# Graph, LSTM and batch-norm kernel: another order of turns and banks, deferred statistics, batch norms by halves and from PSUM, last normalisations moved off GpSimd

### What does this kernel compute?

```python
h = relu(einsum('ts,bsh->bth', adj, x @ Wg0 + bg0))
h = relu(einsum('ts,bsh->bth', adj, h @ Wg1 + bg1))          # [64, 128, 128]
for p in range(1, 5):                                        # LSTM over windows of p positions
    nw = 128 // p
    wins = h[:, :nw * p, :].reshape(64 * nw, p, 128)
    last = lstm_last(Wih[p-1], Whh[p-1], bih[p-1], bhh[p-1], wins)
    h = h.at[:, arange(nw) * p + (p - 1), :].set(last.reshape(64, nw, 128))
x = layernorm(x + h)
agg = einsum('nm,bmd->bnd', A_hat, x).reshape(-1, 128)       # A_hat: normalised adj + I
h = relu(batchnorm(agg @ W1.T + b1, g1, be1))                # 256 channels
out = batchnorm(h @ W2.T + b2, g2, be2)                      # 128 channels
return layernorm(x + out.reshape(64, 128, 128))
```

### What was edited?

The turns alternate to the end: the two consecutive turns of stream 1 move from steps 23 and 24, in one window, to steps 20 and 21, in two windows. The early transposes take the other stream's banks from the last one down, and a step waits for a bank's copy only where it writes that bank. On VectorE, the windows' last parts aren't put behind the next turn in the last steps, and the W1 statistics of several groups come later. The first batch norm is worked out for one half of the channels at a time, and the first round of W2 products goes by halves. The second one's statistics are taken from the bank and the bias is put into the mean; ScalarE adds the bias for the last group. GpSimd's ten normalisations go to VectorE (seven) and ScalarE (three), with group 0's cut into four.

```diff
 EARLY_ROUNDS = 2
-EARLY = {(1, FIRST_P4 + 4): (0, 1), (0, FIRST_P4 + 6): (2,), (1, FIRST_P4 + 5): (3,),
-         (0, FIRST_P4 + 7): (4,), (1, FIRST_P4 + 6): (5,), (1, FIRST_P4 + 7): (6, 7)}
+EARLY = {(0, FIRST_P4 + 5): (0,), (1, FIRST_P4 + 5): (1, 2), (0, FIRST_P4 + 6): (3,),
+         (1, FIRST_P4 + 6): (4,), (0, FIRST_P4 + 7): (5,), (1, FIRST_P4 + 7): (6, 7)}
...
-def early_bank(s, k, c):
-    return 1 + c if (s, k) == (1, NSTEP - 1) else 4 * (1 - s) + c
-def turn_before(s, k):
-    return (1, k - 2) if s == 0 else (0, min(k + 1, NSTEP - 1))
-def early_before(s, k):
-    last = EARLY.get(turn_before(s, k), ()) if (s, k) != (1, NSTEP - 1) else ()
-    return max(last) + 1 if last else 0
 def turns():
     for k in range(NSTEP):
         yield 0, k
-        if k < FIRST_P4 - 1:
+        if k < FIRST_P4 - 1 or k > FIRST_P4 + 4:
             yield 1, k
         elif k >= FIRST_P4:
             yield 1, k - 1
-    yield 1, NSTEP - 1
+        if k == FIRST_P4 + 4:
+            yield 1, k
+TURNS = tuple(turns())
+def turn_before(s, k):
+    return TURNS[TURNS.index((s, k)) - 1]
+def early_bank(s, c):
+    return 4 * (1 - s) + 3 - c
...
-        BN2_DVE, BN2_ACT = (0, 2), (1, 3, 4, 5)
+        BN2_DVE, BN2_ACT = (0, 2) + tuple(range(9, G)), (1,) + tuple(range(3, 9))
         def bn2_ready(n):
-            if n in BN2_DVE:
-                return bn2_dve, BN2_DVE.index(n) + 1
-            return (bn2_act, BN2_ACT.index(n) + 1) if n in BN2_ACT else (bn2_pool, n - 5)
+            return (bn2_act, BN2_ACT.index(n) + 1) if n in BN2_ACT else (bn2_dve, GB + BN2_DVE.index(n))
...
-            pool.wait_ge(bn_ready, 2)
-            for n in range(6, G):
-                nc.gpsimd.tensor_scalar(outT[:, grp(n)], outT[:, grp(n)], bnsm[:, 6, 2:3], bnsm[:, 7, 2:3],
-                                        ALU.mult, ALU.add).then_inc(bn2_pool, 1)
...
-                if early_before(s, k):
-                    pe.wait_ge(raw_out, early_before(s, k))
+                laid = EARLY.get(turn_before(s, k), ()) if k else ()
                 hi, lo = (windows(x, p, half, i, j) for x in (h_hi, h_lo))
                 for c, gate in enumerate(gates_of(j)):
                     if k:
                         pe.wait_ge(w.gate_read, min(gates_before(s, k - 1) + c + 1, gates_before(s, k)))
+                    if 3 - c < len(laid):
+                        pe.wait_ge(raw_out, laid[3 - c] + 1)
                     last = split_products(wb(bank[4 * s + c], p), ihw(p), gate, hi, lo, True, j == 0)
                     if j == 0:
                         last.then_inc(w.gate_done, 1)
@@ -487,9 +479,8 @@
                     of, ko = turn_before(s, k)
                     if n == 0:
                         sums_ready(pe, 0)
-                    pe.wait_ge(win[of].gate_read, min(gates_before(of, ko) + early_bank(s, k, c) % 4 + 1,
-                                                      gates_before(of, ko + 1)))
-                    to_nat(n, early_bank(s, k, c))
+                    pe.wait_ge(win[of].gate_read, gates_before(of, ko) if n == 0 else gates_before(of, ko) + 4 - c)
+                    to_nat(n, early_bank(s, c))
...
+            def second_product(q, h):
+                return nc.tensor.matmul(bank[q][:, :], w2T[:, h, :], hr[:, q, h, :], start=h == 0, stop=h == HC - 1)
+            for h in range(HC):
                 for q in range(Q):
-                    if r:
-                        pe.wait_ge(w2_read, (r - 1) * Q + q + 1)
+                    pe.wait_ge(hr_ready, h * Q + q + 1)
+                    last = second_product(q, h)
+                    if h == HC - 1:
+                        last.then_inc(w2_done, 1)
+            for r in range(1, ITERS):
...
+                if q < Q - 1:
+                    pe.wait_ge(w2_read, G - Q + q + 1)
+                else:
+                    pe.wait_ge(w2_last, 1)
...
+                    if n:
+                        pe.wait_ge(*bn2_ready(n))
                     for k in range(GB):
+                        if n == 0:
+                            pe.wait_ge(bn2_dve, k + 1)
...
-            for s, k in turns():
+            for s, k in TURNS:
                 window_gates(s, k)
-                if (s, k) == (1, NSTEP - 2):
-                    normalise(0, 1)
-                elif (s, k) == (1, NSTEP - 1):
+                if (s, k) == (1, NSTEP - 1):
                     agg_out(0, 0)
                     agg_out(0, 1)
                 window_tanh(s, k)
-                if (s, k) == (1, NSTEP - 2):
+                for step in EARLY:
+                    if turn_before(*step) == (s, k):
+                        for c, n in enumerate(EARLY[step]):
+                            raw_group(n, early_bank(step[0], c))
+                if (s, k) == (0, FIRST_P4 + 6):
+                    ln_root(0, ln_var, ln_sd)
+                elif (s, k) == (1, FIRST_P4 + 6):
+                    normalise(0, 1)
+                elif (s, k) == (0, FIRST_P4 + 7):
                     normalise(0, 2)
-                for step in EARLY:
-                    if turn_before(*step) == (s, k) and step != (1, NSTEP - 1) or (
-                            (s, k) == (1, NSTEP - 2) and step == (1, NSTEP - 1)):
-                        for c, n in enumerate(EARLY[step]):
-                            raw_group(n, early_bank(*step, c))
-                if (s, k) == (1, FIRST_P4 + 5):
-                    ln_root(0, ln_var, ln_sd)
             ln_root(1, ln_var, ln_sd, 1)
...
+            bn_root(1, 0)
+            bn_root(2, 1)
+            for h in range(HC):
+                act.wait_ge(bn_ready, h + 1)
                 for q in range(Q):
-                    if r:
-                        act.wait_ge(w2_done, (r - 1) * Q + q + 1)
+                    second_in(0, q, h)
+            for r in range(1, ITERS):
...
+            act.wait_ge(st2_done, G)
+            nc.scalar.activation(outT[:, grp(G - 1)], bank[Q - 1][:, :], ACT.Identity,
+                                 bias=vecs[:, V_B2:V_B2 + 1]).then_inc(w2_last, 1)
+            bn_root(3, 2)
+            act.wait_ge(bn_ready, 3)
...
+            for n in (1, 3, 4, 5, 6):
+                second_norm(n)
             last_root(0)
+            second_norm(7)
+            second_norm(8)
             scale_group(0, 0)
             scale_group(0, 1)
             last_root(1)
...
-                if j == p - 1 and (s, k) not in ((1, FIRST_P4 + 3), (1, NSTEP - 1)):
-                    left = left or (s, k)
-                else:
-                    if left:
-                        step_parts(*left)
+                left = (s, k) if j == p - 1 and k <= FIRST_P4 + 3 and (s, k) != (1, FIRST_P4 + 3) else None
+                if not left:
                     step_parts(s, k)
                 if s == 0 and FIRST_P4 < k <= FIRST_P4 + 4:
                     add_early(0, k - FIRST_P4 - 1)
                 if s == 1 and FIRST_P4 <= k < FIRST_P4 + 4:
                     add_early(1, k - FIRST_P4)
-                if (s, k) == (0, FIRST_P4 + 5):
-                    raw_stats(0, 1)
-                elif (s, k) == (1, FIRST_P4 + 4):
-                    raw_stats(2)
-                elif (s, k) == (0, FIRST_P4 + 6):
+                if (s, k) == (1, FIRST_P4 + 4):
+                    raw_stats(0)
+                elif (s, k) == (0, FIRST_P4 + 5):
+                    raw_stats(1, 2)
+                elif (s, k) == (1, FIRST_P4 + 5):
                     raw_stats(3)
                     ln_variance(ln, 0, ln_var, 1)
-                elif (s, k) == (1, FIRST_P4 + 5):
+                elif (s, k) == (0, FIRST_P4 + 6):
                     raw_stats(4)
                     ln_factors(ln, 0, ln_sd, ln_ready, 1)
                 elif (s, k) == (1, FIRST_P4 + 6):
+                    raw_stats(5)
+                elif (s, k) == (0, FIRST_P4 + 7):
                     normalise(0, 0)
...
-                    if q < 2:
+                    if q < len(behind):
                         group_stats(behind[q])
                 ln_variance(ln, r % 2, ln_var, r + 1)
                 dve.wait_ge(x1_act, 2 * (r - 1))
                 ln_factors(ln, r % 2, ln_sd, ln_ready, r + 1)
                 normalise(r, 0)
-            group_stats(0, 1)
-            layer_norm(2, (2, 3))
-            group_stats(4)
-            layer_norm(3, (5, 6))
-            group_stats(*range(7, G))
+            group_stats(0)
+            layer_norm(2, (1,))
+            group_stats(2)
+            layer_norm(3, (3, 4))
+            group_stats(*range(5, G - 1))
...
-            dve.wait_ge(st1_done, HC * G)
-            for h in range(HC):
+                V.scalar_tensor_tensor(out=shift, in0=scale, scalar=neg, in1=beta, op0=ALU.mult,
+                                       op1=ALU.add).then_inc(bn_ready, 1)
+            def first_aggregate(h):
+                dve.wait_ge(st1_done, HC * (G - 1) + h + 1)
                 bst.then(V.bn_aggr(mv[:, h, :], st1[:, h, :, :].rearrange("p a s -> p (a s)")))
```

(123 more changed lines are left out.)

### Where does the old version spend its time?

One profiled execution on the slowest core, in us unless ns is written; L12 is line 12 of the kernel. 1 busy time (PEld: TensorE's weight loads), 2 busy tenths in 40 slices (PEclk: granted clock), 3 DMA queues, 4 the chain that ended last, 5 costly groups with the idle time before them and its releaser, 6 DMA issues.

```text
span 428.7 us, 5730 instructions
## 1 busy us (share of the span) xinstructions
PE 412.4 (96%) x2082; PEld 328.9 (77%) x2082; DVE 331.0 (77%) x719; ACT 294.2 (69%) x534; POOL 22.6 (5%) x32
## 2 busy tenths in 40 slices
PE   9999999998999999999999999989999899899993
PEld 9999998986878888999998888868867555344762
DVE  5687768677787778778777788888699876688896
ACT  1466756686768767676767656666988988794376
POOL 2730000000000000000000000000000000000700
PEclk9999999999999999999999999999999999999998
DMA  8330300008100000000000000000000000000045
GB/s 296 136 99 1 99 2 0 2 0 341 52 0 2 1 1 2 0 2 0 0 2 0 2 1 0 2 1 0 2 0 2 2 0 2 0 0 0 2 167 224
DMA packets 5930, 15.44 MB, mean 36 GB/s; under 512 B 784, under 2 KB 1296, under 8 KB 5520
## 3 DMA queue, kind: packets, MB, share of 16 engines
q1 hardware_dynamic: 5616, 14.83, 9.3%
q10 hardware_dynamic: 288, 0.26, 0.2%
HBM read 10.90 MB, written 4.19 MB: 35 GB/s over the span
## 4 chain that ended last, share of the span: by engine, by line
PE 62%; DVE 23%; ACT 12%; issue 2%; DVEq 0%; ACTq 0%
PE bank L389 13%; PE bank L393 13%; PE bank L390 13%; PE bank L399 10%; PE bank L594 6%; PE bank L532 3%; ACT x L797 2%; DVE lnst L1150 2%; DVE x_res L986 2%; DVE hbuf L965 2%; ACT gg L684 1%; DVE cell L952 1%; DVE gi L950 1%; DVE st L1071 1%; PE bank L513 1%
## 5 line engine op out<-in xcount | busy, mean ns | idle before, releaser
L389 PE MATMUL bank<-h_hi,lw_lo 128*128 128x512 f32 (+1 forms) x182 | 70.9, 390 | 2.7 <-ACT x L688 1.6
L390 PE MATMUL bank<-h_hi,lw_hi 128*128 128x512 f32 (+1 forms) x182 | 70.8, 389 | 0.0
L393 PE MATMUL bank<-h_lo,lw_hi 128*128 128x512 f32 (+1 forms) x182 | 70.7, 388 | 0.0
L684 ACT ACTIVATE gg<-cell 128x512 f32<-128x512 f32 (+1 forms) x50 | 30.6, 613 | 53.5 <-DVE cell L952 39.8
L389 PE MATMUL bank<-hs_hi,lw_lo 128*128 128x512 f32 (+1 forms) x128 | 49.6, 388 | 1.1 <-DVE hs_hi L978 1.1
L623 ACT ACTIVATE gi<-bank,lbias 128x512 f32<-128x512 f32 (+1 forms) x66 | 44.0, 667 | 7.8 <-PE bank L393 6.3
L393 PE MATMUL bank<-hs_lo,lw_hi 128*128 128x512 f32 (+1 forms) x128 | 49.2, 385 | 0.0
L390 PE MATMUL bank<-hs_hi,lw_hi 128*128 128x512 f32 (+1 forms) x128 | 48.9, 382 | 0.0
L623 ACT ACTIVATE go<-bank,lbias 128x512 f32<-128x512 f32 (+1 forms) x66 | 44.6, 675 | 0.0
L623 ACT ACTIVATE gg<-bank,lbias 128x512 f32<-128x512 f32 (+1 forms) x66 | 44.3, 671 | 0.0
L389 PEld LDWEIGHTS bank<-h_hi,lw_lo 128*128 128x128 f32 x182 | 34.2, 188 | 10.5 <-ACT x L688 1.8
(11 more groups left out here) (124 smaller groups left out, 772.0 us busy)
## 6 DMA issues: line engine op xcount, KB each, us to landing
x_res<-xs_dram SPq DMA_DIRECT2D x2, 2048.0 KB, 9.4
out_dram<-x SPq DMA_DIRECT2D x16, 256.0 KB, 2.0
xt_in<-xT_dram SPq DMA_DIRECT2D x15, 256.0 KB, 3.7
lw_raw<-lw_dram SPq DMA_DIRECT2D x1, 1536.0 KB, 8.4
mats<-mats_dram SPq DMA_DIRECT2D x1, 384.0 KB, 5.3
lw_raw<-lw_dram SPq DMA_DIRECT2D x1, 256.0 KB, 5.1
xt_in<-xT_dram ACTq DMA_DIRECT2D x1, 192.0 KB, 3.3
mats<-mats_dram SPq DMA_DIRECT2D x1, 192.0 KB, 3.0
```

What stands on the lines that cost most here:

```text
L389: nc.tensor.matmul(out, lw_lo[:, wk, cols], hi, start=start, stop=False)
L390: nc.tensor.matmul(out, lw_hi[:, wk, cols], hi, start=False, stop=False)
L393: return nc.tensor.matmul(out, lw_hi[:, wk, cols], lo, start=False, stop=stop)
L684: nc.scalar.activation(gg[:, s, 0:n], cell[:, s, 0:n], ACT.Tanh).then_inc(w.tanh_ready, 1)
```

### What were the times without the change?

| | us |
|---|---|
| median of 3 runs (lowest, highest) | 430.83 (429.93, 431.45) |
| profiled execution, its own time | 430.48 |
| its span | 428.7 |
| TensorE matmul busy | 412.4 (96%) |
| VectorE busy | 331.0 (77%) |
| ScalarE busy | 294.2 (69%) |
| GpSimd busy | 22.6 (5%) |
| GpSimd's ten second-batch-norm normalisations (line 376) | 7.95, from 399.45 to 407.40 |
| chain that ended last | TensorE 62%, VectorE 23%, ScalarE 12% |

### What was expected?

The prediction took TensorE, with holes, to bound the kernel up to the W1 products. Its terms, 2.1 + 1.0 + 1.0 + 0.76 + 0.3 + 0.7 = 5.9 us, gave 425.0 us, range 421.5 to 428.5.

### Faster or slower?

Change in run time: -0.57%.

The changed kernel takes 428.01 us (median of 5 runs, 427.73 to 428.78), the kernel before 430.83 us (median of 5, 429.85 to 431.45). The ratio is 0.9943, with a 95% interval of 0.9924 to 0.9963: 2.8 us faster, just under half of the 5.9 us of the forecast sum. The profiled span goes from 428.7 to 425.9 us.

The account below looks back on a forecast made before the run.

Parts of the forecast that it names:

- Turns: Up to the W1 products: waits by bank and moved turns give 2.5 us back, less 0.3 to 0.5; 2.1 in the sum.
- TensorE's new wait of 1.05 us for group 0's sums: In the turns: group 0's transpose comes closer behind its sums, costing 0.3 to 0.5 us.
- Statistics put off: Ahead of the next layer norm: four postponed W1 statistics take 2.38 us off the chain, counted as 1.0 us.
- First batch norm by halves: Ahead of ScalarE's first output: saves one of two aggregates and most of one statistic, counted as 1.0 us.
- Second norm's statistics from the bank: In the second norm's chain: statistics from the bank drop a bias add of 0.76 us.
- Last stage: Last stage: VectorE takes seven more groups, 4.8 us at most, against faster small operations and filled idle time; gains about 0.7 us.
- the cut: Second norm: cutting group 0 in four gives 0.3 us, counted apart from the last stage's 0.7 us.
- the move: Last stage: GpSimd's groups go to VectorE (seven) and ScalarE (three), for a gain of about 0.7 us.

### Why the forecast sum was twice the gain

The forecast was 425.0 us, from a sum of 5.9 us gained; 428.01 us were measured, near the slow end of the range of 421.5 to 428.5. The main cause of the smaller gain is that the turns, worth 2.1 us in the forecast, brought nothing: alone they made the transposes of group 12 come 0.25 us later. The last stage was 1.6 us worse than forecast and the first batch norm 0.7 us; only the put-off statistics gave more than forecast, by about 1 us. Times below are profiled ones and count from the start of VectorE's first 128x768 addition, ahead of the first turn that changed; times above 200 us, and those in rows, count from the start of the span. Where a stretch has two times, the second is that of the kernel before unless said otherwise.

**Turns: forecast 2.1 us, measured none.** The step that failed was to take TensorE's waits of 1.64 us for the raw copies and 1.0 us for a hidden state as time of the kernel. Both waits went, as foreseen. But the turns alone, put into the kernel before, gave 431.16 us against 430.41, and the transposes of group 12, TensorE's first work behind the third round's layer norm, came 0.25 us later (91.83 against 91.58). Three stretches add up to that. Up to ScalarE's table load for the early root the change gains 0.39 us (54.35 against 54.74) and no more, since there VectorE's cell, hidden-state and statistics work, with the tanh on ScalarE in between, takes the chain over from TensorE. From the table load to the last turn's gates it loses 0.85 us (15.04 against 14.19): ScalarE's two normalisations stand behind a tanh that it waits 0.91 us for, where one of them filled the wait before. From the gates to the first W1 product 0.71 us come back (2.94 against 3.65), which makes 0.25 us at that product. Beyond it VectorE's layer norm is the next bound, and in the kernel with the turns alone TensorE's wait for it grew from 1.29 to 1.74 us. Putting the two normalisations into the gap ahead of the tanh brought the first W1 product 0.85 us and the end 0.9 us forward. Removing TensorE's new wait of 1.05 us for group 0's sums, which I had priced at 0.3 to 0.5 us, brought nothing (the first W1 product at 72.32 against 72.33 in the changed kernel).

**Statistics put off: forecast 1.0 us, measured 1.9.** The whole change reaches group 12's transposes at 89.92 us, the turns alone at 91.83. The forecast let TensorE's own work cap the gain, rightly, but too low: four statistics of 0.6 us left VectorE's queue there, TensorE's wait of 1.74 us (1.29 without the turns) vanished whole, and the chain from the first W1 products to these transposes is TensorE's now. The put-off statistics cost nothing later: from those transposes to the additions of x that TensorE makes ahead of the W2 products it takes 27.31 us against 27.41.

**First batch norm by halves: forecast 1.0 us, measured 0.3.** From those x additions to the first W2 product it takes 4.79 us against 5.09. The step left out was ScalarE's order: the second half's root stands in its queue ahead of all first-half outputs, and waits for VectorE's second aggregate. With that root issued behind two of these outputs the stretch takes 4.02 us, and the forecast 1.0 us is there.

**Second norm's statistics from the bank: forecast 0.76 us, measured 0.78.** From the start of TensorE's second additions of x, behind the W2 products, to the first normalisation it takes 2.91 us against 3.69.

**Last stage: forecast 1.0 us gained (0.3 by the cut, 0.7 by the move), measured 0.57 lost.** From the first normalisation to the last scale it takes 26.04 us against 25.47, and 25.49 with the ten groups back on GpSimd. The step that failed was the balance of VectorE's work against what GpSimd's absence and VectorE's idle time give back. GpSimd's company had cost VectorE's three small operations 1.4 us (0.61, 0.63 and 0.69 us against 0.17 each), and without it the first scale starts 1.8 us sooner (5.54 against 7.31 us after the first normalisation). Then VectorE's seven groups come, at 0.45 us each under the 0.69 of the forecast. Two of them, 11 and 15, fill waits for a root and add 0.15 us to the chain; the other five stand in it nearly whole, so that all seven add 2.36 us. That is 0.6 us more than came back: the third round's scales already start 0.57 us later than before (19.38 against 18.81). The cut of group 0 into four, forecast at 0.3 us, brought nothing beside GpSimd (25.49 against 25.47 us for the stage). Groups 12 to 14 in the chain of the changed kernel:

```profile
410.04 0.45 DVE outT L1165
410.48 0.80 DVE lnst L1179 x4
411.28 0.45 DVE outT L1165
411.73 0.80 DVE lnst L1179 x4
412.53 0.45 DVE outT L1165
```

The Trainium skill, on the page "SBUF — State Buffer", section "SBUF: two separate sides", says that VectorE and GpSimd share a port pair, held by one of them for a whole instruction, for VectorE operations with two SBUF inputs or in a fast mode. The trace agrees: the three small operations, of 0.61, 0.63 and 0.69 us, each have two SBUF inputs and end within 0.02 us of the end of a GpSimd instruction (at 403.66, 404.41 and 406.66 us, GpSimd's at 403.64, 404.40 and 406.64). What the move is worth in all the page doesn't say; here it lost 0.55 us (26.04 against 25.49).

The sum of what was measured behind the common start is -0.25 + 1.91 + 0.10 + 0.30 + 0.78 - 0.57 = 2.27 us. The other 0.53 us of the span lie ahead of the first changed turn, where eight profiles differ by up to 1.0 us; what makes that difference stays open. Open is also how much of the 1.05 and 0.56 us that TensorE waits in the turns could still be had once VectorE's queue is shortened: nothing was tried on that. And no run has the three repairs together: the two normalisations ahead of the tanh, the later root, and GpSimd's ten groups back. Alone they end 0.9, 0.7 and 0.6 us sooner than the changed kernel, in separate stretches, so my estimate for all three is about 2 us.

### What carries over to other kernels?

Before crediting a wait of the bottleneck engine, add up the other engines' turn, round trips included: here TensorE needed 6.05 us for a turn (its early transposes start at 285.39, 291.47 and 297.52 us in the kernel before) and VectorE with the tanh 6.1 to 6.3 (tanh at 284.28, 290.40 and 296.72 in the changed kernel), and closing TensorE's holes only handed the chain over. When a chain is cut in two so that its first part can be used early, follow the order of every queue between them; one operation of the second part, issued ahead, took 0.7 of 1.0 us here. Work moved off a slow engine onto the one that bounds the stage costs its full length there unless it fills a wait (2.36 of 3.15 us here), and what the slow engine's company cost has to be counted operation by operation.

### What did the runs show of the hardware?

A switch of ScalarE's function table took 1.28 us each way. Around the early root it is two loads for one operation of 0.22 us (the changed kernel's timeline):

```profile
297.86 1.28 ACT L709 ACT_TABLE_LOAD   x1
299.15 0.22 ACT L709 ACTIVATE lnsm<-lnsm 128x16 f32<-128x16 f32 x1
299.39 1.28 ACT L628 ACT_TABLE_LOAD   x1
300.68 0.69 ACT L628 ACTIVATE gf<-bank,lbias 128x512 f32<-128x512 f32 x1
```

The Trainium skill, on the page "ScalarE: Activation LUTs", section "What ACT_TABLE_LOAD costs", gives 1283 ns for the load and about 1380 ns of draining on top. The load agrees; no such drain shows here, where the rows follow each other without a gap. I had also not expected that company slows VectorE so unevenly. With GpSimd on ten 128x512 groups, VectorE's 128x128 normalisations take 0.45 us each instead of 0.28. Two of its small operations take 0.56 and 0.69 us instead of 0.17, but one of the same kind, which starts at 400.17 us, just as a GpSimd instruction ends, keeps its 0.17. VectorE's statistics of 128x128 in a bank stay at 0.22 us with and without GpSimd.
